# Masking half of the key tiles after the Exp, on GpSimd, in a two-layer cross-attention kernel

### What does this kernel compute?

```python
Q = query @ Wq.T + bq
K = key @ Wk.T + bk
V = value @ Wv.T + bv
...
energy = jnp.einsum('bhqd,bhkd->bhqk', Q, K) / np.sqrt(HEAD_DIM).astype(np.float32)
energy = jnp.where(mask == 0, jnp.float32(-1e+20), energy)
attention = jax.nn.softmax(energy, axis=-1)
x = jnp.einsum('bhqk,bhkd->bhqd', attention, V)
```

### What does the change do?

Even key tiles of the second layer get no additive mask any more. Their Exp is multiplied in place, by GpSimd, by an int32 0/1 mask (`shown`), on the int32 view of the float32 Exp, and their value matmul waits for that. Odd tiles keep the additive mask: in the first seven steps a ScalarE copy for 12 of 16, identity matmuls for the other 4; in the last step identity matmuls for all 16. For queries without any visible key, GpSimd sums the mask's rows, and the additive masks and the queries are multiplied by a 0/1 column or row, which goes through DRAM once; the last of these, the multiplication of the queries, is in VectorE's evacuation of the query projection. GpSimd makes `shown` in four operations after it has quantised the feed-forward weights.

```diff
+def masked_by_act(k, i):
+    return i % 2 == 1 and i % 8 != 1 and k < STEPS - 1
...
@@ q_dve, second layer @@
-                    mark(e.tensor_scalar(qf[L][:, half, :], PS[:, 2 + half, :], col(CBQ + half), float(DH) ** -0.5,
-                                         ALU.add, ALU.mult))
+                    mark(e.scalar_tensor_tensor(out=qf[L][:, half, :].rearrange("p (b t) -> p b t", b=B),
+                                                in0=PS[:, 2 + half, :].rearrange("p (b t) -> p b t", b=B),
+                                                scalar=col(CBQ + half), in1=keepq.unsqueeze(1).broadcast_to([128, B, T]),
+                                                op0=ALU.add, op1=ALU.mult))
@@ at_pe_scores @@
-                if L == 1 and hh % 2 == 0 and (i % 2 or i < 2):
+                if L == 1 and hh % 2 == 0 and i % 2 and not masked_by_act(k, i):
                     e.matmul(PS[:, bank, :].rearrange("p (h t) -> p h t", h=2), identb[:, :],
                              maskTs[:, i:i + 1, :].broadcast_to([128, 2, T]), start=True, stop=False,
                              skip_group_check=True)
-                elif L == 1 and hh == 0:
-                    e.wait_ge(sem("at_masked"), at_count(0, k, NT // 2 - 1, i // 2))
+                elif hh == 0 and L == 1 and i % 2:
+                    e.wait_ge(sem("at_masked"), masked_upto(k, i))
...
-                             start=(L == 0), stop=True, skip_group_check=True)
+                             start=(L == 0 or i % 2 == 0), stop=True, skip_group_check=True)
@@ at_pe_values @@
-            e.wait_ge(sem("at_exp"), at_count(L, k, NT, i + 3))
+            if L == 1 and i % 2 == 0:
+                e.wait_ge(sem("at_capped"), at_count(0, k, NT // 2, i // 2 + 1))
+            else:
+                e.wait_ge(sem("at_exp"), at_count(L, k, NT, i + 3))
@@ at_act_step @@
-                if L == 1 and i + 2 < NT and i % 2 == 0:
+                if L == 1 and i + 2 < NT and masked_by_act(k, i + 2):
                     e.wait_ge(sem("at_exp"), at_count(L, k, NT, i + 3))
-                    e.activation(PS[:, 0:2, :].rearrange("p a (h t) -> p (a h) t", h=2),
+                    e.activation(PS[:, 2:4, :].rearrange("p a (h t) -> p (a h) t", h=2),
                                  maskTs[:, i + 2:i + 3, :].broadcast_to([128, HG, T]), ACT.Identity)\
                         .then_inc(sem("at_masked"), 1)
...
+        def at_pool(e):
+            for k in range(STEPS):
+                for i in range(0, NT, 2):
+                    e.wait_ge(sem("at_exp"), at_count(1, k, NT, i + 3))
+                    to = probs(i).bitcast(I32).rearrange("p (h t) -> p h t", h=HG)
+                    e.tensor_tensor(to, to, shown[:, i // 2:i // 2 + 1, :].broadcast_to([128, HG, T]), ALU.mult)\
+                        .then_inc(sem("at_capped"), 1)
@@ mask_pool, after the 16 pieces @@
+            for h in range(2):
+                e.wait_ge(sem("mask_done"), PIECES)
+                e.tensor_tensor(rowsum[:, h, :], masks[:, h, 0:S // 2], masks[:, h, S // 2:S], ALU.add).then_inc(sem("mask_done"), 1)
+            n = S // 4
+            for step in range(11):
+                e.wait_ge(sem("mask_done"), SUMMED + step - 11)
+                e.tensor_tensor(rowsum[:, :, 0:n], rowsum[:, :, 0:n], rowsum[:, :, n:2 * n], ALU.add).then_inc(sem("mask_done"), 1)
+                n //= 2
...
+            for h in range(2):
+                e.tensor_scalar(masks[:, h, :], masks[:, h, :], keepcol[:, h:h + 1], 1.0, ALU.mult, ALU.mult)\
+                    .then_inc(sem("mask_done"), 1)
+            e.wait_ge(sem("keep_moved"), 80)
+            e.tensor_tensor(maskTs, maskTs, keeprow.unsqueeze(1).broadcast_to([128, NT, T]), ALU.mult)\
+                .then_inc(sem("mask_done"), 1)
...
+        def shown_pool(e):
+            e.wait_ge(sem("wq_done"), 3)
+            for h in range(4):
+                e.tensor_scalar(shown[:, 4 * h:4 * h + 4, :], pairs[:, 4 * h:4 * h + 4, 0, :], 0.0, 1.0,
+                                ALU.is_equal, ALU.mult).then_inc(sem("mask_done"), 1)
+            e.wait_ge(sem("mask_done"), SHOWN)
```

More of the change, by code:

```diff
@@ L39 @@
 MASKED = -1e20
+MASKED_BF16 = -(173 / 128) * 2.0 ** 66
+PIECES = 16
+SUMMED = PIECES + 13
+KEEP = SUMMED + 1
+KEPT = KEEP + 4
+SHOWN = KEPT + 4
 LOWEST = -3.0e38
@@ L74, in bank_turn, with masked_upto @@
     return n + max(0, n - DONE[L]) // UNITS
+def masked_by_act(k, i):
+    return i % 2 == 1 and i % 8 != 1 and k < STEPS - 1
+def masked_upto(k, i):
+    return sum(masked_by_act(kk, ii) for kk in range(k + 1) for ii in range(i + 1 if kk == k else NT))
 def unit(u):
@@ L101, in build @@
         q_dram = [nc.dram_tensor(f"q_parts{L}", (3, H * DH, R), BF16, kind="Internal").ap() for L in range(2)]
+        keep_dram = nc.dram_tensor("keep_rows", (4, 128), F32, kind="Internal").ap()
         bias_dram = nc.dram_tensor("bias_vectors", (H, 128 + 2 * VEC), F32, kind="Internal").ap()
@@ L194, in build @@
         maskTs = Tz[:, 2 * S:4 * S].rearrange("p (i t) -> p i t", i=NT)
+        pairs = maskTs.rearrange("p (i two) t -> p i two t", two=2)
+        keepcol = cols[:, 52:54]
+        keepcolq = cols[:, 54:56]
+        keeprow = Pz[:, 6144:6144 + T]
+        keepq = Pz[:, 8192:8192 + T]
+        rowsum = Pz[:, 4096:8192].rearrange("p (t s) -> p t s", t=2)
+        shown = Pz[:, 4096:8192].bitcast(I32).rearrange("p (i t) -> p i t", t=T)
         gateq = Tz[:, 4 * S:4 * S + KC * FI].rearrange("p (k n) -> p k n", k=KC)
@@ L797, in at_act @@
                 e.wait_ge(sem("rows_proj"), PROJ["ssm"] + RT)
-                e.wait_ge(sem("mask_done"), 16)
+                e.wait_ge(sem("mask_done"), KEPT)
                 for hh in range(HG):
@@ L1160, in mask_pool, with mask_keep, keep_spread @@
                                 ALU.is_equal, ALU.mult).then_inc(sem("mask_done"), 1)
+            for h in range(2):
[6 more added lines that the diff above has]
+                n //= 2
+            e.wait_ge(sem("mask_done"), SUMMED)
+            e.tensor_scalar(keepcol, rowsum[:, :, 0], (S - 0.5) * MASKED_BF16, 1.0, ALU.is_gt, ALU.mult).then_inc(sem("mask_done"), 1)
+            e.wait_ge(sem("mask_done"), KEEP)
+            e.tensor_scalar(keepcolq, keepcol, float(DH) ** -0.5, 1.0, ALU.mult, ALU.mult).then_inc(sem("mask_done"), 1)
+            for h in range(2):
[4 more added lines that the diff above has]
+                .then_inc(sem("mask_done"), 1)
+            e.wait_ge(sem("mask_done"), KEPT)
+        def shown_pool(e):
[4 more added lines that the diff above has]
+            e.wait_ge(sem("mask_done"), SHOWN)
+        def mask_keep(e):
+            e.wait_ge(sem("mask_done"), KEEP)
+            e.wait_ge(sem("mask_done"), KEEP + 1)
+            for t in range(4):
+                e.dma_start(keep_dram[t].unsqueeze(1), cols[:, 52 + t:53 + t]).then_inc(sem("keep_moved"), 16)
+            e.wait_ge(sem("keep_moved"), 64)
+            e.dma_start(keeprow, keep_spread(0)).then_inc(sem("keep_moved"), 16)
+        def keep_spread(t):
+            return bass.AP(keep_dram.tensor, keep_dram.offset + 128 * t, [[0, 128], [1, T]])
         def mix_dve(e):
@@ L1188, in mix_pe @@
         def mix_pe(e):
-            e.wait_ge(sem("ld_mix"), 16 * 4)
+            e.wait_ge(sem("ld_mix"), 16 * 5)
             keep_busy(e, 17)
@@ L1593, in _ @@
             at_load_all_and_masks(sp)
+            mask_keep(sp)
             sp.wait_ge(sem("at_pv"), NT * (2 * NG - 1) + 4)
@@ L1615, in _ @@
                 sp.dma_start(to, A[name]).then_inc(sem("ld_mix"), 16)
+            sp.dma_start(keepq, keep_spread(2)).then_inc(sem("ld_mix"), 16)
             sp.dma_start(wq[1], A["wq1"]).then_inc(sem("ld_wq1"), 16)
             sp.wait_ge(sem("rows_proj"), PROJ["ssm"] + RT)
-            sp.wait_ge(sem("mask_done"), 16)
+            sp.wait_ge(sem("mask_done"), KEPT)
             for q in range(4):
@@ L1663, in _ @@
             wq_pool(pool)
+            shown_pool(pool)
+            at_pool(pool)
             ln_pool(pool, 4)
@@ L1750, in _ @@
             ln_dve(dve, 3)
+            dve.wait_ge(sem("ld_mix"), 16 * 5)
             q_dve(dve, 1)
             dve.wait_ge(sem("ln_norm"), 4 * RT)
-            dve.wait_ge(sem("ld_mix"), 16 * 4)
             for r in range(RT):
@@ L1804, in _ @@
             pe.wait_ge(sem("at_zero"), 2)
-            pe.wait_ge(sem("mask_done"), 16)
+            pe.wait_ge(sem("mask_done"), KEPT)
             at_pe(pe, 1)
```

### What does the profiler show before the change?

One profiled execution on the slowest core, in us unless ns is written; L12 is line 12 of the kernel. 1 busy time (PEld: TensorE's weight loads), 2 busy tenths in 40 slices (PEclk: granted clock), 3 DMA queues, 4 the chain that ended last, 5 costly groups with the idle time before them and its releaser, 6 DMA issues.

```text
span 1345.2 us, 25765 instructions
## 1 busy us (share of the span) xinstructions
PE 1258.7 (94%) x9111; PEld 656.5 (49%) x9111; DVE 1019.0 (76%) x2290; ACT 910.2 (68%) x1090; POOL 258.6 (19%) x205
## 2 busy tenths in 40 slices
PE   7859989999999999979999969999999999999986
PEld 4536634444544456536656621455555545545543
DVE  4317889999999993269999569788888888884476
ACT  2316756677667667547777273799989999999813
POOL 2212203332220000019999141000000000000000
PEclk9979979999999999989999975899999999999998
DMA  4798886576665401105666876134444443400000
GB/s 148 232 249 275 266 230 141 149 179 167 143 149 111 89 19 66 40 0 178 199 207 198 193 196 141 33 77 85 80 81 86 76 90 72 91 7 25 1 0 17
DMA packets 101262, 161.02 MB, mean 120 GB/s; under 512 B 9072, under 2 KB 57712, under 8 KB 100640
## 3 DMA queue, kind: packets, MB, share of 16 engines
q1 hardware_dynamic: 99664, 158.13, 46.2%
q10 hardware_dynamic: 1488, 1.42, 0.4%
HBM read 114.34 MB, written 45.18 MB: 119 GB/s over the span
## 4 chain that ended last, share of the span: by engine, by line
PE 79%; DVE 7%; issue 5%; ACT 4%; DMA 3%; SPq 2%; POOL 1%; POOLq 0%; ACTq 0%; DVEq 0%
PE PS L577 18%; PE PS L532 17%; PE PS L564 16%; PE PS L282 7%; PE PS L291 6%; PE PS L556 4%; PE PS L974 2%; DMA Pz<-in_ctxT 1%; ACT Pz L697 1%; PE PS L835 1%; SPq L469 1%; ACT Pz L699 1%; PE PS L413 1%; PE PS L905 1%; DVE Pz L620 1%
## 5 line engine op out<-in xcount | busy, mean ns | idle before, releaser
L699 ACT ACTIVATE Pz<-PS 128x1024 f32<-128x1024 f32 x488 | 483.5, 1019 | 147.5 <-PE PS L564 147.0
L620 DVE CUSTOM_DVE_ANT_0 Pz<-PS,Tz 128x512 bf16<-128x512 f32 x512 | 335.0, 690 | 75.3 <-PE PS L532 75.0
L532 PE MATMUL PS<-Kz,Qz 96*128 96x512 bf16 x1024 | 369.0, 401 | 19.6 <-DMA Qz<-q_parts 11.0
L564 PE MATMUL PS<-Qz,Kz 99*128 99x256 bf16 x2048 | 330.2, 275 | 5.8 <-ACT Pz L697 3.0
L617 DVE TENSOR_REDUCE mx<-PS 128x1 f32<-128x512 f32 x448 | 289.6, 686 | 14.1 <-PE PS L532 13.5
L577 PE MATMUL PS<-Pz,Vz 128*17 128x256 f32 x4096 | 272.3, 384 | 0.2 <-ACT Pz L699 0.2
L564 PEld LDWEIGHTS PS<-Qz,Kz 99*128 99x128 bf16 x2048 | 195.1, 98 | 133.0 <-issue 16.2
L532 PEld LDWEIGHTS PS<-Kz,Qz 96*128 96x128 bf16 x1024 | 99.7, 98 | 179.6 <-DVE mx L620 69.3
L577 PEld LDWEIGHTS PS<-Pz,Vz 128*17 128x17 f32 x4096 | 94.3, 97 | 141.8 <-issue 50.7
L703 ACT ACTIVATE PS<-Tz 128x1024 f32<-128x1024 bf16 x120 | 123.4, 1028 | 3.8
L407 POOL TENSOR_TENSOR rstd<-vare,nhalf 128x2 f32<-128x2 f32 x12 | 8.9, 742 | 527.1 <-DVE vare L391 527.1
(11 more groups left out here) (218 smaller groups left out, 1268.3 us busy)
## 6 DMA issues: line engine op xcount, KB each, us to landing
k_parts<-Pz SPq DMA_DIRECT2D x192, 128.0 KB
Kz<-k_parts SPq DMA_DIRECT2D x64, 384.0 KB, 4.8
v_ones<-Pz SPq DMA_DIRECT2D x32, 544.0 KB, 4.8
Vz<-v_ones SPq DMA_DIRECT2D x64, 272.0 KB, 6.1
Pz<-in_ctxT SPq DMA_DIRECT2D x32, 512.0 KB, 4.1
Kz<-k_parts SPq DMA_DIRECT2D x64, 256.0 KB, 5.6
Kz<-k_parts SPq DMA_DIRECT2D x64, 128.0 KB, 6.0
Pz<-in_mask_pieces SPq DMA_DIRECT2D x16, 512.0 KB, 6.9
```

The source lines that it names most:

```text
L532: e.matmul(PS[:, unit_bank(L, k, u) if bank is None else bank, :], Qz[0:ROWS, o:o + 128], Kz[b][0:ROWS, hh, c * CH:c * CH + CH], start=Tru ...
L564: m = e.matmul(PS[:, bank, o:o + T], Kz[b][0:KROWS, hh, i * 128:i * 128 + 128], Qz[0:KROWS, q:q + T], start=(L == 0), stop=True, skip_grou ...
L620: e.tensor_tensor_reduce(junk[:, u % 3, :], ps, masks[:, tt, c * CH:c * CH + CH], 1.0, LOWEST, ALU.add, ALU.max, to).then_inc(sem("at_seen ...
L699: m = e.activation(probs(i), PS[:, 2 * (i % 2):2 * (i % 2) + 2, :].rearrange("p a n -> p (a n)"), ACT.Exp)
```

### How long did it take before?

| What | Before |
|---|---|
| time, median of 3 runs | 1349.57 us |
| span of the profiled execution | 1345.2 us |
| TensorE matmul busy | 1258.7 us, 94% |
| VectorE busy | 1019.0 us, 76% |
| ScalarE busy | 910.2 us, 68% |
| GpSimd busy | 258.6 us, 19% |

### Did it help?

Change in run time: -1.2%.

The kernel takes 1331.89 us (median of 4 runs, 1330.71 to 1336.12) against 1348.8 us for the kernel before (now the median of 4 runs): 16.9 us less, half of the 33 us that were forecast. The ratio on record is 0.9883, 95% interval 0.9862 to 0.9904, which is 13 to 19 us. The profiled execution took 1332.1 us with a span of 1330.1 us, 15.1 us less than the span before.

A forecast was written before the change was run, and what follows sets the result against it. TensorE was taken to pace the second attention, with ScalarE as co-limit after the change. Savings of 24 to 35 us in seven steps and about 5 us in the last, less about 1 us preparation, gave about -33 us: 1316 us, range 1296 to 1362.

The forecast's parts named there:

- 24 to 35 us less in the first seven steps: Second layer's attention, first seven steps: 3.5 to 5 us less per step, 24 to 35 us for seven.
- about 5 us less in the last step: Last step of the second layer's attention: loses all 15 ScalarE copies, counted as only about 5 us less.
- 1 us more of preparation: Longer preparation of the queries and the 0/1 mask costs about 1 us.
- The forecast's first claim: Second layer's attention: TensorE sets the pace, busy 49.95 of 50 us; removing mask matmuls saves 5 to 7 us per step.
- a pair with a copy is limited by ScalarE: First seven steps, three pairs of four: ScalarE needs 3.06 us, becomes co-limit and hides part of TensorE's gain.
- is covered by the matmuls between: GpSimd's product per pair, 2.3 to 2.55 us against 3 us, is covered by matmuls between an Exp and its values.
- paced by ScalarE alone: Last step: paced by Exp and copies together, 34.3 us of ScalarE in 40.
- The rival: Int32 product at 3.54 ns an element: GpSimd paces at about 3.7 us a pair, about 1395 us; slower had chance 0.26.
- the forecast's 2.3 to 2.55 us: GpSimd's product per pair, two inputs and 1,024 elements: twice the 512-element product, 2.3 to 2.55 us.

### Why the forecast of 33 us faster was wrong

The change gave 16.9 us, 15.1 us in the spans of the two profiled executions. The forecast was the sum of three terms: 24 to 35 us less in the first seven steps (the sum of 33 takes about 29 of them), about 5 us less in the last step, 1 us more of preparation. The spans show 21.8 us less in the seven steps, 3.4 us more in the last one and 3.3 us more outside them. Of the 17.9 us that are missing the last step makes 8.4, the seven steps 7.2 and the rest 2.3.

**What the gain is.** The kernel is faster because 26 of 34 identity matmuls per step left TensorE, which paced the second attention. A pair of key tiles with them takes 3.28 us, without them 2.84. With all odd tiles put back on identity matmuls the step went from 50.00 to 53.15 us (53.33 before the change) and the kernel to 1355.3 us, although ScalarE then copied nothing. The forecast's first claim, TensorE sets the pace and 5 to 7 us of its work leave each step, holds: 12 pairs x 0.44 = 5.3 us; that is 0.22 us for each identity matmul. The two matmuls of a step's first tile left as well, at the boundary between two steps; what they gave was not measured by itself.

**What ScalarE gives back.** The forecast said that a pair with a copy is limited by ScalarE. It is: without the copies the three pairs fall from 3.11, 2.92 and 2.87 to 2.84 us, and the step from 50.00 to 48.84. A further 0.59 us a step go at the boundary, which the forecast did not have: a conversion of 8 elements on VectorE, on the way to the maximum of the next step, takes 845 ns in place of 172, because it stands until GpSimd's product ends; TensorE then waits 0.9 us there for VectorE's reductions (0.2 with a product of 64 elements). With a product of 64 elements the conversion takes 172 ns and the step 49.41 us; with 64 small memsets ahead of that product it is 341 ns and 49.55 us; with a long product that no matmul waits for it is 775 ns and 49.93 us. So the step follows the conversion, whether matmuls wait for the product or not. Together: 5.3 - 1.16 - 0.59 = 3.5; 3.33 us were measured in steps 1 to 5. The forecast had 3.5 to 5 us and 24 to 35 us for seven steps; they gave 21.8. The first of them gave only 1.5; its first pair took 4.38 us (3.27 before), in a stretch (850 to 860 us) with a granted clock of 0.58 (0.85 before), and why the clock was lower there was not tested. With the 64-element product the seven steps take 349.93 us, with the full one 353.56: the product makes 3.6 of the 7.2 us that the seven steps miss.

**The step that failed: the last one.** The forecast gave it a gain of about 5 us, because ScalarE's copies leave it; it lost 3.4 (61.26 to 64.62 us). The relief that it counted is there: with a product of 64 elements the last step takes 55.41 us, 5.9 less than before. But the full product costs 9.2 us of it (64.62 - 55.41). The forecast had set only the wait between Exp and value matmul against the relief, and held that the product, shorter than a pair of 3 us, is covered by the matmuls between. The last step has less to cover it, since TensorE makes no units of a next step there: with the 64-element product its plain pairs take 2.41 us, and one full product takes 2.37. Still, that wait is the smaller part: the same wait made of memsets, with hardly any product, cost at most 2.1 us, and a long product that no matmul waits for cost 2.9 us. The two together are 5.0 us; the rest of the 9.2 comes only with the full product that both holds VectorE up and is waited for. What the trace of the change shows beside the wait is VectorE: it normalises the output and computes decays there, from SBUF to SBUF, and its copies take 1,358 ns in place of 427, its scalings 1,233 in place of 487, one decay operation 2.5 us in place of 0.35. TensorE stands 3.0 us for one of those scalings. Behind the stand its granted clock is 0.68 and 0.64 of full speed in two stretches of 5 us, a mix of its two levels (2.4 and 1.2 GHz), and the value matmuls of two tiles take 1.84 in place of 0.99 us; 6.35 us of matmuls run at the lower level, of which half, an estimated 3.2 us, is the price. Stand, clock and TensorE's 2.4 us of waiting for products add up to 8.6 of the 9.2 us; with the 64-element product TensorE has neither wait. The granted clock fell, behind a stand of 3.0 us, in all three traces that had the full product in the last step, and in none of the five that had it shortened, followed by a long one that no matmul waits for, delayed by memsets or taken out there. It fell in the kernel before as well, behind a stand of 1.9 us for ScalarE; with the last step masked as before that stand came again and the clock did not fall, and the step took 59.67 us in place of 61.26. So a stand does not always bring a fall, and against a last step without one the change loses about 5 us (64.62 - 59.67). That the stand causes the fall is read from the order in the trace and not shown; no run held TensorE for 3 us in another way.

The forecast also read the last step as paced by ScalarE alone (34.3 of 40 us busy). The same row shows TensorE busy for 38.4 of the 40 us, and in the whole last step before TensorE waited for ScalarE for 4.6 us.

The Trainium skill's page "SBUF — State Buffer", section "Who interferes with whom", says that copies, casts and `tensor_scalar` on VectorE can take a port pair that GpSimd shares, and that whichever comes second blocks for the whole instruction of the first. This trace agrees: the conversion from SBUF to SBUF began inside a product and ended 0.03 us after it, while VectorE's reductions of scores with one input in PSUM stayed at 690 ns before and after.

**The preparation** was forecast at 1 us; the span shows 2.1 us more ahead of the attention and 1.2 us behind it. Neither can be put down to the change: with the same code up to there the first units of the attention started between 799.7 and 802.5 us in the traces of the experiments, and 1.7 of the 2.1 us are one group of matmuls at 585 us (5.37 against 3.67 us) in a stretch (580 to 600 us) with a granted clock of 0.89 against 0.93. The new GpSimd work in the first layer ended at 499 us, and the 0/1 mask was ready at 828 us, 19.5 us before the first product.

**The rival**, an int32 product at the 3.54 ns an element of the mask conversion, did not come: 2,371 ns for 1,024, inside the forecast's 2.3 to 2.55 us. The row that suggested it turned int32 into bf16, and such operations stayed at 3.63 us.

What mends part of it: with the last step alone masked as before the kernel takes 1325.85 us, 0.9826 of before (0.9791 to 0.9861), against 1331.89 us and 0.9883 with the change.

### What carries over to other kernels?

Before giving GpSimd long operations, list VectorE's operations from SBUF to SBUF in the same stretch and ask which of them sits in a chain that TensorE waits for: here the pairs inside a step, where VectorE reads PSUM, paid nothing that the runs show, while the boundary paid 0.59 us for one conversion of 8 elements, and the last step, with its small copies and scalings, by the trace an estimated 6.2 of 9.2 us. Cost the last iteration by its own rows, not as one more of the loop: it lacks the work that covers a wait in the others. Shorten or move the GpSimd work there. Where work moves from one busy engine to the next, the gain is what the second engine's own time per iteration leaves.

### What did the runs show that was not expected?

An int32 product of two inputs runs on GpSimd at 2,371 ns for 1,024 elements, where a compare that turns as many from or into int32 takes 3,630. Memsets of one element per partition, shown with 98 to 104 ns each, followed each other every 32 ns (20 in 0.64 us), and a row of 64 of them still held VectorE's copies up (1,237 ns against 427). Steps 1 to 5 agree with each other within 0.02 us in every trace, so that half a microsecond per step could be read from a single profile, while the stretch ahead of them moved by up to 2.8 us with the same code.
